# Forming y with the features as stationary operands of TensorE, in a fused DLRM tower

## The edit

`form_yt`, the copy to `yt_sb` and `turn_y` go for all blocks but the last. Instead `form_y` loads 128x128 of `xt` (one feature, one half) as the stationary operand and streams the 32 weight columns, so that rows of samples arrive in `y_ps` directly: 16 features x 2 halves. It stands in the next frame where `turn_y` stood, half before and half after `fold_z0`. Layer 1 gets 6 instead of 5 slices on ScalarE. VectorE takes a first quarter of the inner products in four blocks (1, 4, 8, 12) instead of three (1, 6, 11).

```diff
--- before.py
+++ after.py
@@ -38,10 +38,10 @@
 WARM = {"first": 28, "second": 22, "last": 14, "tail": 10, "end": 8}
 PROD_RING = 3
 INTRA = 6
-VECTOR_INNER = (1, 6, 11)
+VECTOR_INNER = (1, 4, 8, 12)
 PIECES = 2
 OP = NF // PIECES
-SLICES = {1: 5, 2: 6}
+SLICES = {1: 6, 2: 6}
 TURN = ("feat", "mlp_a", "mlp_b", "yt", "mlp_c")
 MLP_SLOTS = ("mlp_a", "mlp_b", "mlp_c")
 MLP_GROUP = 4
@@ -243,7 +243,7 @@
                 return 0 <= frame - 2 < NB
             if kind in MLP_SLOTS:
                 return ends_step(frame, kind)
-            return frame < NB
+            return frame == LAST
 
         def turn(frame, kind):
 
@@ -546,7 +546,7 @@
                     act.wait_ge(multiplied, product(b, 0, half) + 1)
                 if (q, half) == (0, 0) and b >= 2:
                     act.wait_ge(multiplied, product(b - 1, 0, 0))
-                    act.wait_ge(turn_ready, turn(b - 2, "yt") + 1)
+                    act.wait_ge(y_turned, b - 1)
                     if b == 2:
                         act.wait_ge(intra_first, 3 * NQ)
                     else:
@@ -696,7 +696,6 @@
                 rectify(b, 2)
                 copy_tile(b + 1, 1, 0)
                 copy_tile(b + 1, 1, 1)
-                move_yt(b)
                 sum_outer(b - 1, 2, 0, OP // 2)
                 rectify(b, 3)
                 mlp_in(frame, "mlp_c")
@@ -845,6 +844,21 @@
                                        start=(half == 0), stop=(half == HALVES - 1))
                 mm.then_inc(turn_ready, 1)
 
+            def form_y(b, first, last):
+
+                if not 0 <= b < NB:
+                    return
+                if first == 0:
+                    pe.wait_ge(copied, tile(b, 3, 1) + 1)
+                    if b > 0:
+                        pe.wait_ge(outer_done, piece(b - 1, 2, NF - 1) + 1)
+                for f in range(first, last):
+                    for half in range(HALVES):
+                        mm = pe.matmul(y_ps[:, f % QF, f // QF, :, :].rearrange("p l o -> p (l o)"), xt[:, b % 2, half, f, :],
+                                       w12_sb[:, half, :], start=(half == 0), stop=(half == HALVES - 1))
+                if last == NF:
+                    mm.then_inc(y_turned, 1)
+
             def turn_y(b):
                 if not 0 <= b < NB:
                     return
@@ -948,8 +962,9 @@
                 contract(b, "u0")
                 sum_pairs(b - 1, 4)
                 transpose_tile(b, 3, 0)
-                turn_y(b - 1)
+                form_y(b - 1, 0, NF // 2)
                 fold_z0(b - 1)
+                form_y(b - 1, NF // 2, NF)
                 contract(b, "u1")
                 form_feat(b - 2)
                 transpose_tile(b, 3, 1)
@@ -960,7 +975,6 @@
                 contract(b, "sq")
                 transpose_tile(b + 1, 0, 1)
                 contract(b, "u3")
-                form_yt(b)
                 contract(b, "u4")
                 transpose_tile(b + 1, 1, 0)
                 transpose_tile(b + 1, 1, 1)
@@ -972,12 +986,12 @@
                 transpose_tile(b + 1, 2, 0)
                 sum_pairs(b, 2)
                 sum_pairs(b, 3)
-            turn_y(LAST - 1)
             transpose_tile(LAST, 2, 1)
             transpose_tile(LAST, 3, 0)
             contract(LAST - 1, "i1")
             contract(LAST, "u0")
             sum_pairs(LAST - 1, 4)
+            form_y(LAST - 1, 0, NF)
             contract(LAST, "u1")
             form_feat(LAST - 2)
             fold_z0(LAST - 1)
```

## The program it belongs to

```python
e = stack([tbl_f[ids[:, f]] for f in range(16)], axis=1)      # (2048, 16, 256)
def cin(x, Ws, bs):                    # x (B,16,256), Ws (3,16,256), bs (3,16)
    xk, outs = x, []
    for i in range(3):
        z = einsum('bfe,bge->bfge', x, xk).reshape(B, 256, 256)
        z = swapaxes(z, 1, 2)
        z = einsum('bcl,oc->bol', z, Ws[i]) + bs[i][None, :, None]
        z = sum(relu(z), axis=-1)      # (B, 16)
        outs.append(z)
        xk = broadcast_to(z[:, :, None], (B, 16, 256))
    return concatenate(outs, axis=1)
h = concatenate([cin(e), dense_ctx], axis=1)                  # (2048, 64)
h = maximum(h @ W_top1 + b_top1, 0)                           # 512 wide
h = maximum(h @ W_top2 + b_top2, 0)                           # 256 wide
y = h @ W_top3
```

## Where the time went without the edit

| | |
|---|---|
| time, median of 3 | 569.75 us (568.87 to 570.12) |
| profiled execution | 570.16 us, span 568.3 us |
| PE busy | 470.0 us (83%) |
| VectorE (DVE) busy | 543.5 us (96%) |
| ScalarE (ACT) busy | 498.0 us (88%) |
| GpSimd (POOL) busy | 467.0 us (82%) |
| granted TensorE clock, mean | 0.973 |
| chain that ended last | DVE 47%, ACT 28%, PE 12%, issue 10% |

### Profiler output for the unedited kernel

The page is one execution under the profiler, slowest core; times in us unless marked ns, Lnnn a source line. Parts: engine busy times, 40 slices in busy tenths (PEclk is TensorE's granted clock), DMA queues, the critical chain, the costliest instruction groups (busy, mean ns, idle before and its releaser), DMA issues.

```text
span 568.3 us, 10832 instructions
## 1 busy us (share of the span) xinstructions
PE 470.0 (83%) x4014; PEld 193.3 (34%) x4014; DVE 543.5 (96%) x332; ACT 498.0 (88%) x1470; POOL 467.0 (82%) x354
## 2 busy tenths in 40 slices
PE   6578677877878787888888889798969988789988
PEld 6224223232323233333333333233333423233344
DVE  1999999999999999999999998999999999999995
ACT  1244888999999999989999998999999999999776
POOL 6778888888888888888888888988888888887811
PEclk9799999999999999989999899898999999999999
DMA  3442212122212122221222121222212212110000
GB/s 98 118 144 84 72 51 76 57 58 63 66 57 75 56 67 74 57 72 54 73 65 63 54 72 57 66 67 82 57 57 66 66 57 75 56 57 2 1 2 0
DMA packets 14334, 35.43 MB, mean 62 GB/s; under 512 B 5493, under 2 KB 5879, under 8 KB 14266
## 3 DMA queue, kind: packets, MB, share of 16 engines
q0 software_dynamic: 12288, 33.57, 20.6%
q1 hardware_dynamic: 1994, 1.17, 0.8%
HBM read 34.71 MB, written 0.01 MB: 61 GB/s over the span
## 4 chain that ended last, share of the span: by engine, by line
DVE 47%; ACT 28%; PE 12%; issue 10%; POOL 2%; DMA 1%; ACTq 0%; DVEq 0%; POOLq 0%
DVE prod L418 38%; ACT outer L619 15%; PE z_ps L810 7%; DVE outer L466 6%; ACT outer L609 4%; ACT sq L564 3%; ACT relu L575 2%; ACT xt L556 2%; POOL x_rows L327 1%; ACT h L640 1%; DVE intra L445 1%; PE turn_ps L882 1%; PE t_ps L773 1%; DVE outer L484 1%; PE turn_ps L878 1%
## 5 line engine op out<-in xcount | busy, mean ns | idle before, releaser
L418 DVE TENSOR_TENSOR prod<-t_ps,xt 128x2048 f32<-128x2048 f32 x190 | 420.4, 2277 | 3.9 <-PE t_ps L773 2.4
L327 POOL DMA_INDIRECT x_rows<-in_tbl,ids_sb x256 | 247.8, 968 | 67.9 <-issue 62.7
L619 ACT ACTIVATE outer<-outer,bias_sb 128x256 f32<-128x256 f32 x487 | 242.7, 521 | 7.3 <-DVE outer L466 7.2
L810 PE MATMUL z_ps<-prod,w_sb 128*32 128x512 f32 x1520 | 188.2, 613 | 44.1 <-DVE prod L418 43.4
L341 POOL TENSOR_TENSOR intra<-xt 128x1024 f32<-128x1024 f32 (+4 forms) x90 | 205.0, 2280 | 7.8 <-ACT xt L556 4.1
L619 ACT ACTIVATION_READ_ACCUMULATOR outer<-outer,bias_sb 128x1 f32 x487 | 104.2, 214 | 0.0
L556 ACT ACTIVATE xt<-t_ps 128x512 f32<-128x512 f32 x128 | 75.7, 608 | 30.7 <-PE t_ps L773 29.3
L466 DVE TENSOR_TENSOR outer<-y_ps,z_all 128x1408 f32<-128x1408 f32 (+3 forms) x66 | 98.9, 1541 | 3.3 <-ACT outer L609 2.9
L773 PE MATMUL t_ps<-ident,x_rows 128*128 128x128 f32 x512 | 80.2, 286 | 17.6 <-DMA x_rows<-in_tbl,ids_sb 7.1
L810 PEld LDWEIGHTS z_ps<-prod,w_sb 128*32 128x32 f32 x1520 | 45.5, 111 | 131.9 <-issue 84.8
L773 PEld LDWEIGHTS t_ps<-ident,x_rows 128*128 128x128 f32 x512 | 55.5, 142 | 75.7 <-issue 50.4
(11 more groups left out here) (61 smaller groups left out, 207.8 us busy)
## 6 DMA issues: line engine op xcount, KB each, us to landing
x_rows<-in_tbl,ids_sb POOLq DMA_INDIRECT x256, 2.7
w_sb<-in_w SPq DMA_DIRECT2D x1, 512.0 KB
feat<-in_dense SPq DMA_DIRECT2D x1, 128.0 KB
w_sb<-in_w SPq DMA_DIRECT2D x1, 128.0 KB
ids_sb<-in_ids SPq DMA_DIRECT2D x1, 120.0 KB, 2.1
ident<-in_identity SPq DMA_DIRECT2D x1, 64.0 KB, 2.1
w_sb<-in_w0t SPq DMA_DIRECT2D x1, 64.0 KB, 2.4
sel_sb<-in_sel SPq DMA_DIRECT2D x1, 48.0 KB, 2.4
```

The costliest lines, as they stand in the source:

```text
L327: pool.indirect_dma_start(out=x_rows[:, par, f, :], out_offset=None, in_=tables[f], in_offset=bass.IndirectOffsetOnAxis(ap=ids_sb[:, NF * ...
L418: dve.tensor_tensor(prod[:, m % PROD_RING, half, :].rearrange("p (f g s) -> p f g s", f=QF, g=QF), t_ps[:, tbank(b, q, half), :, :].unsque ...
L619: act.activation(outer[:, o // OP, o % OP, :], outer[:, o // OP, o % OP, :], ACT.Relu, bias=bias12_sb[:, layer - 1, o:o + 1], accum_out=z_ ...
L810: mm = pe.matmul(z_ps[j * GR:(j + 1) * GR, m % 2, 0:n], w0_sb[:, half, slot, :], src[:, half, j * n:(j + 1) * n], start=(slot == 0 and hal ...
```

## Timing with the edit

Change in run time: +25.0%.

The kernel after takes 713.74 us (median of 10, 708.18 to 724.03) against 570.06 us; the ratio is 1.2498, 95% interval 1.2463 to 1.2533. The ratio leaves out the slowest executions (720 us and more), and the profiled one is among them: it took 721.76 us, with a mean granted TensorE clock of 0.832 against 0.973 before.

A forecast was written before the change was run, and what follows sets the result against it. VectorE bounds the kernel before, at 32.3 us a block; the loop through y becomes 36.6 us, 4.3 to 4.9 over. Fourteen blocks add 60 to 69 us, less about 5 us of VectorE work: 632 us, range 602 to 660.

The forecast's parts named there:

- the term for y: TensorE's 64 passes forming y: 0.11 us each, 7.0 us in all, at most 12.2, where four transposes took 0.5.
- the way by which the loop closes: After y: ScalarE waits in program order, VectorE's outer pieces (2.9 us) and next first unit (4.4 us) follow.
- Held up at y, the kernel has hardly any slack: Loop behind VectorE has little slack; y ready near 291.6, so ScalarE's slices start 4.7 us later than 286.9.
- upper bound for y: TensorE forming y: at most 12.2 us, with an unoverlapped load at 0.19 us.
- A block takes 36.6 us, or 37.2 us at 0.12 us a pass: Loop per block: 36.6 us, 4.3 us over 32.3, or 4.9 over with 0.12 us a record.
- Some 5 us of VectorE work are saved or hidden: VectorE: about 5 us of its work, saved or hidden in its new wait, comes off the added time.
- The other side: TensorE's 32-column passes run at half cost, y takes 3.5 us and fits the slack: 567 us; faster 0.05.

## Looking back

### Why the prediction was right in its direction and too low in its time

The main cause of the slowdown of 144 us is that y now takes 10.8 us of TensorE in the middle of a loop that every block has to go through, where its last step had taken 0.6 us, and that TensorE's clock falls to half in the course of it. With the length alone, at a clock that stays up through y (each pass streaming 128 instead of 32 columns, which overwrites part of y and is a probe, not a repair), the kernel took 640.7 us: 71 us over the 570.1 us before. Its mean granted clock was 0.952 against 0.973, so a little of that is still half clock outside y. The clock that falls in y makes the other 73 us, up to 713.7 us.

Two things failed in the prediction: the term for y, with the half clock at nothing, and the way by which the loop closes.

- **Held up at y, the kernel has hardly any slack: right.** With TensorE waiting ahead of y, and no work added to it, the kernel took 646.6 us. As forecast, ScalarE stands in its list until y is there (its slices start 0.1 us after the last pass).
- **The loop closes over VectorE, by its outer pieces and its next first product unit: not what the trace shows.** VectorE did wait 138 us ahead of its outer pieces, where it had waited 3 us before, but hardly anything waited for VectorE: between 60 and 625 us no outer piece stands on the chain that ended last. The loop goes on TensorE from y to the contraction and transposes behind it, to ScalarE's copy, sums, slices of layer 2 and relu, and back to TensorE's sums and contractions, which run without a pause up to the next y. With wide passes, too, the way over the outer pieces is on the chain in only two of 13 blocks.
- **A pass takes 0.11 us, as a full load does, and the 64 passes of y 7.0 us: right at full clock, and the step that failed in this kernel.** The first 32 passes take 3.66 us, which is 0.114 us each. The Trainium skill ("TensorE: Matmul & The Clock Gate", LDWEIGHTS (loading the stationary operand)) gives a load as its columns over 1.2, an estimate of 107 ns for 128; by that rule the trace agrees at full clock. But the second 32 passes took 6.65 us, 0.21 us each, for the clock had fallen from 1.00 to 0.50; that is twice the estimate, and there the measurement decides. Over all blocks y took 10.8 us, and 7.5 us where the clock stayed up. The prediction did give an upper bound for y, 12.2 us from loads that don't overlap, and by its own sum that makes 5.2 us more a block and some 705 us; yet its range ended at 660. The bound covers the measured y by luck, for the loads did overlap and the clock was what fell.
- **A block takes 36.6 us, or 37.2 us at 0.12 us a pass: failed by the same term.** Blocks took 42.8 us. With the clock held up by wider passes they took 37.6 us, close to the sum. In part that is luck, since the sum went over VectorE where the trace goes over TensorE's list (and 0.2 us of it is given no row). What was missing is 5.2 us per block, lost to the half clock: 3.2 us in y, and some 1.9 us in the contraction and transposes behind it (in a block followed through the trace ScalarE's copy waits 2.10 us for them, 0.16 us with wide passes). Neither has a term in the forecast. The mean granted clock was 0.832, against 0.973 before.
- **Some 5 us of VectorE work are saved or hidden: not seen.** With the work between ScalarE and VectorE split anew and y formed as before (six slices, a first quarter in four blocks), the kernel took 571.6 us, ratio 1.002 (0.9993 to 1.0046). The waits of ScalarE's sums for the outer pieces grew from 7.2 to 14.8 us instead.
- **The other side, narrow passes run at half the cost and the kernel gets faster: wrong.** 32 columns instead of 128 save next to nothing per pass (3.66 against 3.74 us for the first 32), and with them the clock falls.

Is TensorE simply full (88% busy after)? Its added work isn't needed for a slowdown: with a wait ahead of y and no work added the kernel lost 76 us. But TensorE's list is part of the loop, and so everything on it near y that takes twice its time at half clock makes the block longer.

With y formed from half of the elements, in 32 narrow passes, the kernel took 602.9 us, and the clock stayed up through y in 11 blocks and fell in 4. Why it did so remains open. The runs show that with everything else kept the clock stayed up through y in all blocks with 128 columns a pass and in none with 32; they don't show where the limit lies. Nor was y put at another place of TensorE's list, so it is open whether the 71 us of its length could be hidden there.

### What to carry to other kernels

Swapping operands to save a copy and transposes can trade a cheap pass for an expensive one: here 16 passes of 32-column loads in four column groups took 1.9 us (with 0.6 us of transposes and a copy of 0.6 us on ScalarE), and 64 passes with full loads took 7.5 us at full clock (measured with 128 columns a pass). The Trainium skill ("TensorEngine Tiling (Array Packing)", When to Use Tiling) tells to swap and to tile by columns where the moving side has 32 columns, which is what the kernel before did; the trace agrees, as this row of the kernel before shows (16 blocks of 16 passes):

```profile
L843 PE MATMUL turn_ps<-xt,w_sb 128*32 128x512 f32 x256 | 30.5, 592 | 0.0
```

Ask where in the loop of waits the new length falls, and close that loop by the lists of the engines and not only by the data. Then ask what the new instruction mix does to TensorE's clock: here a sum at full clock gave 36.6 us a block, and it took 42.8.

### What the runs showed of the hardware that was not expected

TensorE's clock fell to 0.50 while the engine was busy in every 2 us piece of the profile: 64 passes, each a full 128x128 load and 32 columns. It fell in each of 15 blocks. The same passes with 128 columns kept it at 1.00 in all 15 and made the kernel 73 us faster, though they stream four times as much. The clock also fell in an idle wait of 3.7 us (0.98, then 0.50), as the Trainium skill says of the gate ("TensorE: Matmul & The Clock Gate", What's actually happening: it goes by how busy TensorE has been). For the narrow passes the busy share of the profile and the clock part ways, and the measurement decides: a TensorE shown as 100% busy can be granted 1.2 GHz.
